# Routed feed-forward stages in 64-row half tiles, each half with its own expert

### Which function is being tuned?

```python
for e in range(E):
    gu = x2d @ w_gate_up[e]
    gate, up = jnp.split(gu, 2, axis=-1)
    h = jax.nn.silu(gate) * up
    out = out + combine[:, e:e + 1] * (h @ w_down[e])
```

```python
top = jnp.argmax(gate_logits, axis=-1)
h = jax.nn.gelu(jnp.einsum('bte,neh->nbth', x, W1) + b1[:, None, None, :], approximate=False)
y = jnp.einsum('nbth,nhe->nbte', h, W2) + b2[:, None, None, :]
```

### What does the change do?

A tile still has 128 rows, but its rows 0 to 63 and 64 to 127 can belong to two experts. Lists are padded to 64 rows, so there are 25 tiles in place of 32 in `moe` and 10 in place of 12 in `f3`. Each product of 128 output rows becomes two products of 64 output rows with as many columns each: the first half reads the weights in place; the second half reads a copy at a fixed address, one of two. VectorE copies the first weights of the second half's expert (96 or 97 partitions x 1536), two tiles ahead; ScalarE copies the second ones (128 x 576 in `moe`, 128 x 1152 in `f3`), one tile ahead. `take_row` in `f3` works in two halves, with an expert each. The loops now take an odd number of tiles as well. In `moe` the copies lie in the buffers of `x` and `x2`.

```diff
-MOE_TILES = (2 * T + NE * 127) // 128
-TOP1_TILES = (T + NX * 127) // 128
+HT = 64
+MOE_TILES = -(-((2 * T + NE * (HT - 1)) // HT) // 2)
+TOP1_TILES = -(-((T + NX * (HT - 1)) // HT) // 2)
...
             def up(i, p):
                 e = expert(i)
                 pe.wait_ge(w_ready, e + 1)
                 pe.wait_ge(x_moved, i + 1)
+                pe.wait_ge(up_copied, i + 1)
...
                     for a in range(2):
-                        last = nc.tensor.matmul(ps[2 + 2 * p + u][:, 0:BW], xf[0:KU[a], p, a],
-                                                wu[0:KU[a], bass.ds(e, 1), a, u * BW:(u + 1) * BW].rearrange("p e f -> p (e f)"),
-                                                start=a == 0, stop=a == 1)
+                        nc.tensor.matmul(ps[2 + 2 * p + u][0:HT, 0:BW], xf[0:KU[a], p, a, 0:HT],
+                                         wu[0:KU[a], bass.ds(e, 1), a, u * BW:(u + 1) * BW].rearrange("p e f -> p (e f)"),
+                                         start=a == 0, stop=a == 1)
+                        last = nc.tensor.matmul(ps[2 + 2 * p + u][HT:RT, 0:BW], xf[0:KU[a], p, a, HT:RT],
+                                                up_copy[p][0:KU[a], a, u * BW:(u + 1) * BW], start=a == 0, stop=a == 1)
...
+                pe.wait_ge(down_copied, i + 1)
                 for j in range(NH):
-                    last = nc.tensor.matmul(ps[7][:, 0:D], hidt[:, p, j], wd[:, bass.ds(e, 1), j, :].rearrange("p e f -> p (e f)"),
-                                            start=j == 0, stop=j == NH - 1)
+                    nc.tensor.matmul(ps[7][0:HT, 0:D], hidt[:, p, j, 0:HT], wd[:, bass.ds(e, 1), j, :].rearrange("p e f -> p (e f)"),
+                                     start=j == 0, stop=j == NH - 1)
+                    last = nc.tensor.matmul(ps[7][HT:RT, 0:D], hidt[:, p, j, HT:RT], down_copy[p][:, j], start=j == 0, stop=j == NH - 1)
...
+            def copy_down(i, p):
+                act.wait_ge(up_copied, i + 1)
+                wait(act, down_ready, i - 1)
+                e = act.value_load(tile_expert[0:1, bass.ds(i * 2 + 1, 1)], min_val=0, max_val=E - 1)
+                nc.scalar.activation(down_copy[p], wd[:, bass.ds(e, 1)].rearrange("p e j d -> p (e j) d"), ACT.Copy).then_inc(down_copied, 1)
...
                 if ahead >= 2:
                     move_x(i + 2, p)
+                if ahead >= 1:
+                    copy_down(i + 1, 1 - p)
...
+            def copy_up(i, p):
+                e = expert(i, 1)
+                dve.wait_ge(w_ready, e + 1)
+                wait(dve, up_ready, i * 2 - 2)
+                V.tensor_copy(up_copy[p], wu[0:KU[0], bass.ds(e, 1)].rearrange("p e a f -> p (e a) f")).then_inc(up_copied, 1)
...
             def take_row(i, p):
                 dve.wait_ge(x_in[p], i_half(i, p) * 16 + 16)
-                e = expert(i)
-                V.tensor_tensor(rest[:, bass.ds(i, 1), :].rearrange("p t d -> p (t d)"), xs[:, p, D:],
-                                b2[:, bass.ds(e, 1), :].rearrange("p e f -> p (e f)"), ALU.add).then_inc(row_taken, 1)
+                for m in range(2):
+                    lanes, e = slice(m * HT, (m + 1) * HT), expert(i, m)
+                    last = V.tensor_tensor(rest[lanes, bass.ds(i, 1), :].rearrange("p t d -> p (t d)"), xs[lanes, p, D:],
+                                           b2[lanes, bass.ds(e, 1), :].rearrange("p e f -> p (e f)"), ALU.add)
+                last.then_inc(row_taken, 1)
...
             def body(i, p, ahead):
                 if top2 and ahead >= 1:
                     gate(i + 1, 1 - p)
+                if ahead >= 2:
+                    copy_up(i + 2, p)
                 if not isinstance(i, int) or i >= 1:
                     move_y(i - 1, 1 - p)
                 if not top2 and ahead >= 2:
                     take_row(i + 2, p)
```

More of the change, by code:

```diff
@@ L1802, in stage_routed_ffn @@
     HF = FN // BW
+    FN2 = 2 * BW
     KU = [HD if top2 else HD + 1, HD]
-    assert TL * RT >= T * K + E * (RT - 1) - RT + 1 and TL % 2 == 0
+    assert 2 * TL >= (T * K + E * (HT - 1)) // HT and TL >= 6
+    END = (TL - 1) % 2
     with ExitStack() as ctx:
@@ L1818, in stage_routed_ffn @@
         cnt = sb("cnt", [RT, 4, E])
-        tile_cmp, tile_sum, tile_expert = sb("tile_cmp", [1, TL, E]), sb("tile_sum", [1, TL]), sb("tile_expert", [1, TL], I32)
+        tile_sum, tile_expert = sb("tile_sum", [1, 2 * TL]), sb("tile_expert", [1, 2 * TL], I32)
         WIDTH = D if top2 else 2 * D
@@ L1841, in stage_routed_ffn @@
             here = spare[:, K * NR * LISTS * TL:K * NR * (LISTS + 1) * TL].rearrange("p (k t i) -> p k t i", k=K, t=NR)
+            room = [w[:].rearrange("p a t -> p (a t)") for w in env.whole]
+            up_copy = [r[0:HD, 0:2 * FN2].rearrange("p (a f) -> p a f", a=2) for r in room]
+            down_copy = [r[:, 2 * FN2:2 * FN2 + NH * D].rearrange("p (j d) -> p j d", d=D) for r in room]
+            tile_cmp = spare[0:1, K * NR * LISTS * TL:K * NR * LISTS * TL + 2 * TL * E].rearrange("p (i e) -> p i e", e=E)
             at_lane = experts.wd[:, E - 4:E].rearrange("p e j d -> p (e j d)").rearrange("p (k t r) -> p k t r", k=K, t=NR)
@@ L1844, in stage_routed_ffn @@
             bg, b2 = router.bg, router.b2
-            rest = sb("rest", [RT, TL, D])
+            up_copies, down_copies = sb("up_copies", [KU[0], 2, 2, FN2]), sb("down_copies", [128, 2, NH, D])
+            up_copy, down_copy = ([w[:, p] for p in range(2)] for w in (up_copies, down_copies))
+            rest, tile_cmp = sb("rest", [RT, TL, D]), sb("tile_cmp", [1, 2 * TL, E])[:]
             listed, here, at_lane = sb("listed", [RT, K, NR, LISTS, TL]), sb("here", [RT, K, NR, TL]), sb("at_lane", [RT, K, NR, RT])
@@ L1854, in stage_routed_ffn @@
         lists_ready, taken_ready, listed_read = sem("lists_ready"), sem("taken_ready"), sem("listed_read")
-        w_ready = sem("w_ready")
+        w_ready, up_copied, down_copied = sem("w_ready"), sem("up_copied"), sem("down_copied")
         x_in, y_out = [sem("x0_in"), sem("x1_in")], [sem("y0_out"), sem("y1_out")]
@@ L1878, in tiles_loop @@
                 body(i, i, 2)
-            with eng.Fori(1, TL // 2 - 2) as it:
+            turns = (TL - 3) // 2
+            with eng.Fori(1, turns) as it:
                 for u in range(2):
                     body(it * 2 + u, u, 2)
-            for i in range(TL - 4, TL):
+            for i in range(2 * turns, TL):
                 body(i, i % 2, min(2, TL - 1 - i))
@@ L1913, in _ @@
             for p in range(2):
-                sp.wait_ge(y_out[p], 16 * (TL // 2))
+                sp.wait_ge(y_out[p], 16 * ((TL + 1 - p) // 2))
             if norm_out:
@@ L1965, in expert @@
             def expert(i):
-                return pe.value_load(tile_expert[0:1, bass.ds(i, 1)], min_val=0, max_val=E - 1)
+                return pe.value_load(tile_expert[0:1, bass.ds(i * 2, 1)], min_val=0, max_val=E - 1)
             def up(i, p):
@@ L2032, in _ @@
             tiles_loop(pe, body)
-            down(TL - 1, 1)
+            down(TL - 1, END)
             if norm_out:
@@ L2103, in move_hidden @@
                                          ps[(1, 6)[(p * HF + f) % 2]][:, 0:BW], ACT.Copy).then_inc(h_moved, 1)
+            def copy_down(i, p):
[3 more added lines that the diff above has]
+                nc.scalar.activation(down_copy[p], wd[:, bass.ds(e, 1)].rearrange("p e j d -> p (e j) d"), ACT.Copy).then_inc(down_copied, 1)
             move_x(0, 0)
             move_x(1, 1)
+            copy_down(0, 0)
             nonlinear(0, 0)
@@ L2119, in _ @@
                 for p in range(2):
-                    act.wait_ge(y_out[p], 16 * (TL // 2))
+                    act.wait_ge(y_out[p], 16 * ((TL + 1 - p) // 2))
                 read_back(act, 1)
@@ L2221, in _ @@
             dve.wait_ge(rank_ready, 1)
-            link(V.tensor_scalar(cnt[:, 0], ps[6][:, NR * E:(NR + 1) * E], 1.0 / RT, (RT - 1.0) / RT - 0.5 + 0.5 / RT, ALU.mult, ALU.add))
+            link(V.tensor_scalar(cnt[:, 0], ps[6][:, NR * E:(NR + 1) * E], 1.0 / HT, (HT - 1.0) / HT - 0.5 + 0.5 / HT, ALU.mult, ALU.add))
             link(V.tensor_scalar(cnt[:, 0], cnt[:, 0], ROUND, ROUND, ALU.add, ALU.subtract))
@@ L2226, in _ @@
             link(V.tensor_tensor(cnt[:, 3], upto, cnt[:, 0], ALU.subtract))
-            link(V.tensor_scalar(cnt[:, 3], cnt[:, 3], float(RT), None, ALU.mult))
+            link(V.tensor_scalar(cnt[:, 3], cnt[:, 3], float(HT), None, ALU.mult))
             link(V.tensor_tensor(lg[:], ps[6][:, 0:NR * E].rearrange("p (t e) -> p t e", e=E), cnt[:, 3:4].broadcast_to([RT, NR, E]), ALU.add))
@@ L2249, in _ @@
                                 flat3[1][:, 3 * g:3 * g + 3].broadcast_to([RT, 3, RT]), ALU.is_equal).then_inc(lanes_ready, 1)
-            link(V.tensor_tensor(tile_cmp[:], upto[0:1, None, :].broadcast_to([1, TL, E]),
-                                 env.tile_no[0:1, 0:TL, None].broadcast_to([1, TL, E]), ALU.is_le))
-            link(V.reduce_sum(tile_sum[:], tile_cmp[:], AX_X))
```

(24 more changed lines are left out.)

### What does the profiler show before the change?

The page is one execution under the profiler, slowest core; times in us unless marked ns, Lnnn a source line. Parts: engine busy times, 40 slices in busy tenths (PEclk is TensorE's granted clock), DMA queues, the critical chain, the costliest instruction groups (busy, mean ns, idle before and its releaser), DMA issues. The chain is left out here.

```text
span 873.0 us, 16411 instructions
## 1 busy us (share of the span) xinstructions
PE 814.8 (93%) x5930; PEld 583.5 (67%) x5931; DVE 421.1 (48%) x891; ACT 352.8 (40%) x785; POOL 189.9 (22%) x209
## 2 busy tenths in 40 slices
PE   6999989999999899999999879999999999998997
PEld 4666666677775467777658556765678577665775
DVE  5576577788725322222249677772003477722011
ACT  2375544464332023332325665443241545423332
POOL 0561113554400134444300002000000200001332
PEclk9999999999979999999999999999999999989999
DMA  9021100000005877212133001664000055403110
GB/s 314 1 41 26 17 2 1 1 2 1 2 1 157 230 186 206 59 45 47 40 101 90 0 1 31 134 148 127 1 1 1 11 87 109 115 2 113 45 52 31
DMA packets 80141, 56.21 MB, mean 64 GB/s; under 512 B 53254, under 2 KB 73256, under 8 KB 80076
## 3 DMA queue, kind: packets, MB, share of 16 engines
q1 hardware_dynamic: 71644, 41.26, 19.7%
q0 software_dynamic: 4416, 9.84, 4.1%
q10 hardware_dynamic: 4016, 4.23, 1.5%
HBM read 45.96 MB, written 9.35 MB: 63 GB/s over the span
## 5 line engine op out<-in xcount | busy, mean ns | idle before, releaser
L79 PE MATMUL banks<-con 128*128 128x512 f32 (+1 forms) x230 | 103.6, 566 | 3.0 <-DVEq L2268 1.4
L1978 PE MATMUL banks<-moe_wu,moe_xf 96*128 x256 | 89.1, 492 | 1.7 <-ACT moe_xf L2086 0.9
L1978 PEld LDWEIGHTS banks<-moe_wu,moe_xf 96*128 96x128 f32 x256 | 46.0, 189 | 30.0 <-issue 2.2
L79 PEld LDWEIGHTS banks<-con 128*128 128x128 f32 x230 | 43.5, 203 | 31.8 <-issue 28.4
L154 ACT ACTIVATE ln_sq<-x 96x544 f32<-96x544 f32 x32 | 21.0, 656 | 86.3 <-DVE x L146 86.2
L2283 DVE TENSOR_TENSOR moe_hid<-banks,moe_gs 128x384 f32<-128x384 f32 x32 | 17.9, 558 | 76.2 <-PE banks L1978 76.2
L688 PE MATMUL banks<-x,a_wqkv 96*96 96x272 f32 x192 | 48.0, 395 | 0.0
L2140 POOL DMA_INDIRECT moe_xs<-moe_x_rows,moe_taken x32 | 31.4, 981 | 74.8 <-PE banks L1962 53.0
L1216 DVE TENSOR_TENSOR a_kx<-a_k,con 96x1632 f32<-96x1632 f32 x21 | 38.7, 1850 | 8.0 <-ACT a_k L993 7.7
L1181 POOL MEMSET a_q<- 96x60 f32 x3 | 0.4, 147 | 181.8 <-POOLq L2566 91.9
L164 PE MATMUL banks<-ln_sq,con 96*96 96x272 f32 x128 | 35.6, 400 | 4.0 <-ACT ln_sq L154 3.9
(11 more groups left out here) (413 smaller groups left out, 1720.0 us busy)
## 6 DMA issues: line engine op xcount, KB each, us to landing
moe_wu<-in_moe_up SPq DMA_DIRECT2D x16, 576.0 KB, 11.7
f_w<-in_f_e SPq DMA_DIRECT2D x10, 576.0 KB, 8.2
moe_wd<-in_moe_down SPq DMA_DIRECT2D x16, 288.0 KB, 13.0
patch_px<-in_patches SPq DMA_DIRECT2D x4, 768.0 KB, 9.5
a_vt<-a_v_rows SPq DMA_DIRECT2D x72, 36.0 KB
a_v_rows<-a_vtok SPq DMA_DIRECT2D x24, 96.0 KB, 2.1
f_wu<-in_f_up SPq DMA_DIRECT2D x4, 576.0 KB
f_wd<-in_f_down SPq DMA_DIRECT2D x4, 576.0 KB
```

The lines of the kernel that those rows point to most:

```text
L79: self.nc.tensor.matmul(self.ps[bank][:, 0:width], self.ident, self.con[:, 0:width], start=True, stop=True)
L1978: last = nc.tensor.matmul(ps[2 + 2 * p + u][:, 0:BW], xf[0:KU[a], p, a], wu[0:KU[a], bass.ds(e, 1), a, u * BW:(u + 1) * BW].rearrange("p e ...
```

### What were the times without the change?

| what | value |
|---|---|
| time, median of 3 runs | 876.16 us (874.68 to 876.18) |
| time of the profiled execution | 874.83 us |
| its span | 873.0 us |
| TensorE busy in the span | 814.8 us (93%) |
| VectorE, ScalarE, GpSimd busy | 421.1, 352.8, 189.9 us |
| from 310 to 436 us (most of the `moe` loop): TensorE, VectorE, ScalarE busy | 125.33, 29.54, 39.07 of 126 us, granted clock 1.00 |
| from 806 to 873 us (most of the `f3` loop): TensorE, VectorE, ScalarE busy | 60.33, 7.52, 22.36 of 67 us, granted clock 0.98 |

### What was expected?

TensorE was taken to bound both routed loops; with fewer tiles but longer intervals, 6 us less in the first and 8 us less in the last made 14 us less, 862 us, range 846 to 880.

### Did it help?

Change in run time: -2.6%.

| | before | after |
|---|---|---|
| time, median | 875.83 us | 853.42 us |
| span of the profiled execution | 873.0 us | 850.9 us |
| TensorE busy | 814.8 us | 782.4 us |
| VectorE, ScalarE, GpSimd busy | 421.1, 352.8, 189.9 us | 450.2, 367.6, 180.4 us |

The ratio is 0.9742, with a 95% interval of 0.9722 to 0.9761: 22.4 us less. One of four executions of the changed kernel took 1567.1 us, which nothing here explains; it is left out of the ratio, but not of the median (852.73 us without it).

What follows compares the result with a forecast made beforehand.

Steps and rivals of the forecast that it cites:

- What fewer tiles save: Both routed loops: 7 of 32 and 2 of 12 tiles go, saving 29 us and 11 us at the old periods.
- The halves overlap on TensorE: Routed loops' products: 64-row passes on opposite halves should overlap, as sixteen did elsewhere in 0.93 us against 1.46 in sequence.
- The start-up of half a pass: Each product in a routed tile: half a pass extra to start, costing about 0.25 us a tile.
- The copy behind the gate: First routed loop: VectorE's copy follows the gate, so the next first product starts after 2.2 us, not 1.33; about 5.0 us a tile.
- Size of the two loops: First routed loop 125 us against 131, 6 us less; last 57 us against 65, 8 us less.
- The way I had named to a slower kernel: Copy at one element per cycle, 1.7 us: first loop 143 us, last about 59, time 882 us; chance of slower 0.20.

### Why was the prediction right, and where its terms were off?

The main cause of the 22.4 us is the number of tiles: 25 instead of 32 in the first routed loop and 10 instead of 12 in the last. With these numbers of tiles but products of 128 rows and no copies, so that the second half of a tile gets the first half's expert, the kernel took 835.8 us, 39.7 us below the kernel before. Against that stands what tiles of two halves cost, 17.6 us; and most of it, 13.3 us, is one wait, since with VectorE's copy put ahead of its gate (the operation that forms the hidden rows from the first product) the kernel took 840.1 us.

- **What fewer tiles save.** I put it at 29 and 11 us, 40 together. Right: 39.7 us for the kernel with fewer tiles alone, and 28.9 and 9.5 us for the two loops in its profile.
- **The halves overlap on TensorE.** I took this from another stage of the kernel before, where sixteen passes of 64 output rows on alternating halves took 0.93 us instead of 1.46. Right: sixteen passes of the first product took 2.73 us, where eight had taken 2.58 or 2.66. The start-up of half a pass, though, which I counted as 0.25 us a tile, is not there: both halves start within 0.01 us. A tile of halves does cost 0.25 us more once the copy, put ahead of the gate, no longer holds it up (a mean interval of 4.35 us against 4.10); that this is the same number is luck. The trace has it where the product's shape changes: transposes start 2.68 or 2.73 us after the first product instead of 2.58 or 2.66, the next transposes 0.39 after those instead of 0.33, the second product 0.31 after instead of 0.22. "TensorEngine Tiling (Array Packing)" of the Trainium skill says under Key Properties that a change of tiling mode drains TensorE. Longer steps at just these places agree with that; no run took the changes of shape away alone.
- **The copy behind the gate.** I predicted that the next first product would start 2.2 us after the gate's start instead of 1.33, an interval of 5.0 us. The trace has 2.23 and a mean interval of 4.95 us, 5.05 without the short first one. The copy began 1.04 us after the gate's start (about 1.0 predicted, though 0.56 for the gate and the 0.57 that I named make 1.1) and took 0.96 us: I had put 1.1, though the rate that I named (645 ns for 816 elements) gives 1.2. From its end to the product another 0.23 us passed, for which the sum had left 0.1. So the wait was the right one, but that its terms add up this closely is in part luck.
- **Size of the two loops.** This term was too small. I put the interval before at 4.1 us, where the two starts that I had read are 4.19 apart and the loop's intervals were 4.11 and 4.19 by turns; I multiplied it by the tiles, 25 x 5.0 against 32 x 4.1, and got 6 us for the first loop. From its first product to its last second product it gained 8.4 us: 24 intervals of 4.95 instead of 31 of 4.10, with the same run-out behind them. The last loop and its end gained 8.6 us, where I had 8.
- **Everything outside the loops.** I had nothing for it; the profile shows 5.1 us. About 4 of them came with a clock that was granted more of the time in three stretches whose lines the change leaves alone (0.78 instead of 0.71, 1.00 instead of 0.88, 1.00 instead of 0.78). Whether that belongs to the change stays open, for of the kernel before there is one profile. In the profiles of the three kernels of the experiments the wide attention also ended 1.0 to 1.2 us earlier than before, and the products of the quantised feed-forward also took 29.4 to 29.5 us instead of 30.7. But of the twelve products ahead of the last loop, 6.68 us before, one of these kernels (the copy ahead of the gate) took 6.67. A further 0.4 us are shorter list operations (three of 759 ns on 576 elements before, of 627 ns on 450 after). The rest, about half a microsecond, was not traced.

So the time came out at 853.4 us instead of 862: the direction and the mechanism held, and the sum missed 3 us in the loops and 5 outside them. The way I had named to a slower kernel, a copy at one element per cycle of 1.7 us, did not come: it ran at 0.96 us.

### What carries over to other kernels?

When padding is by tile, a tile shared by two owners can cost TensorE little, here 0.25 us on 4.10, if each gets one half of the array's output columns; take evidence from such products elsewhere in the same trace. The bill then comes on the engines that prepare the second operand: place that work where an engine already waits for something, ahead of the wait and not behind it, for here swapping two instructions of VectorE was worth 13.3 us of 853. Count the intervals of a pipelined loop, not its tiles, and leave room in the range for stages that the change does not touch.

### What did the runs show that I had not expected?

TensorE started passes for the idle half of its array ahead of earlier ones in the program: with four passes of the other half ahead it began after 0.14 us, and with twelve ahead it began when three were left. Moving all passes of one half ahead of the other's cost the first loop only 0.12 us a tile and the last one 1.26 us, not the 2.9 and 4 us that I had expected; the kernel took 871.05 us in its one execution. And a pause that the profile put down to no engine, twenty times up to 0.5 us, was a wait for a VectorE copy that had ended just before.
